# Wide attention: a second addition of exponentials on GpSimd and VectorE, and memsets behind the first norm

## What was changed

The pair sums of each head get one more addition, block 0 plus block 1: on GpSimd for heads 0 and 1, two pair additions later, and on VectorE for heads 2 and 3, in the middle of its maxima. The row sums then read one block for each head, four matmuls for eight. The memsets of the k buffers start when the first four normalised tiles are written, and TensorE waits for them at the first step that reads those rows, no longer before its first instruction. The last group has no pair additions in either kernel.

```diff
--- before.py
+++ after.py
@@ -821,8 +821,11 @@
                                 "pair_done", "pv_done", "o_copied"))
         sums_done, l_turned, recip_done, r_done, o_done, y_ready, y_added = (
             ph.sem(k) for k in ("sums_done", "l_turned", "recip_done", "r_done", "o_done", "y_ready", "y_added"))
+        quad_done = ph.sem("quad_done")
+        pool_quad_done = ph.sem("pool_quad_done")
+        ON_POOL, ON_DVE = 2, 2
         S_BANK, ST_BANK, PV_BANK, PROJ_BANK, Y_BANK = 0, 3, 5, 6, 7
         RS = 3
 
@@ -867,6 +870,7 @@
             @block.gpsimd
             def _(pool):
 
+                pool.wait_ge(xn_done, TB)
                 for r in range(RQ):
                     pool.memset(k4[r][KROWS:KROWS + 2].bitcast(F32), -1.0).then_inc(set_up, 1)
                 pool.wait_ge(set_up, RQ + 1)
@@ -919,6 +923,10 @@
                                 wait(pool, sums_done, n - 1)
                             pool.tensor_tensor(e_pair[:, j, :, :], e[r][:, j, 0:2, :], e[r][:, j, 2:4, :], ALU.add
                                                ).then_inc(pair_done, 1)
+                            if j >= 2:
+                                pool.wait_ge(pair_done, HG * (n - 1) + j - 1)
+                                pool.tensor_tensor(e_pair[:, j - 2, 0, :], e_pair[:, j - 2, 0, :],
+                                                   e_pair[:, j - 2, 1, :], ALU.add).then_inc(pool_quad_done, 1)
                     if st.has(5):
                         n = st.n(5)
                         pool.wait_ge(o_copied, n)
@@ -977,7 +985,6 @@
 
             @block.tensor
             def _(pe):
-                pe.wait_ge(set_up, RQ + 1)
                 pe.wait_ge(wide.loaded, 16 * wide.LOADS)
 
                 def turn_x(batch):
@@ -1062,10 +1069,11 @@
                 def sums(st):
                     n = st.n(4)
                     if n < NG:
-                        pe.wait_ge(pair_done, HG * n)
+                        pe.wait_ge(quad_done, ON_DVE * n)
+                        pe.wait_ge(pool_quad_done, ON_POOL * n)
 
                     pe.wait_ge(o_copied, n)
-                    blocks = 2 if n < NG else TB
+                    blocks = 1 if n < NG else TB
                     for kb in range(blocks):
                         for j in range(HG):
                             src = e_pair[:, j, kb, :] if n < NG else e[st.slot(4, 2)][:, j, kb, :]
@@ -1091,6 +1099,8 @@
                         pe.wait_ge(loaded[st.slot(1, RQ)], 16 * 6 * st.use(1, RQ))
                     if st.has(3):
                         pe.wait_ge(row_loaded[st.slot(3, RQ)], 16 * 4 * st.use(3, RQ))
+                        if st.n(3) == 1:
+                            pe.wait_ge(set_up, RQ + 1)
                     for j in range(HG):
                         for b in range(TB):
                             if st.has(1):
@@ -1219,6 +1229,12 @@
                     dve.reciprocal(r_tok[:], r_sb[:].rearrange("p (c b) -> p c b", b=32)[:, :, 0]
                                    ).then_inc(recip_done, 1)
 
+                def add_quad(st, j):
+
+                    dve.wait_ge(pair_done, HG * (st.n(4) - 1) + j + 1)
+                    dve.tensor_tensor(e_pair[:, j, 0, :], e_pair[:, j, 0, :], e_pair[:, j, 1, :], ALU.add
+                                      ).then_inc(quad_done, 1)
+
                 def turn_r(st):
                     n = st.n(5)
                     dve.wait_ge(recip_done, n)
@@ -1316,6 +1332,10 @@
 
                                 dve.wait_ge(xp_ready, st.i + 1)
                                 normalise(dve, g.x_all, g.mean_var, g.rstd, st.i + 2, xn, xn_done)
+                            if (j, qb) == (1, 3) and st.has(4) and st.n(4) < NG:
+                                add_quad(st, 2)
+                            if (j, qb) == (2, 2) and st.has(4) and st.n(4) < NG:
+                                add_quad(st, 3)
                             if (j, qb) == (3, 1) and st.c == 5 and st.has(5):
                                 add_bias(st)
                             if (j, qb) == (3, 2) and st.has(4):
```

## What the kernel has to compute

```python
def _L0_attn_b_ref(x, w_qkv, w_out, b_out, ln_gamma, ln_beta):
    ...
    q, k, v = (qkv[0], qkv[1], qkv[2])
    dots = jnp.einsum('bhnd,bhmd->bhnm', q, k) * scale
    attn = jax.nn.softmax(dots, axis=-1)
    out = jnp.einsum('bhnm,bhmd->bhnd', attn, v)
    out = jnp.transpose(out, (0, 2, 1, 3)).reshape(b, n, HEADS * DIM_HEAD)
    out = out @ w_out + b_out
    mu = jnp.mean(out, axis=-1, keepdims=True)
    var = jnp.mean((out - mu) ** 2, axis=-1, keepdims=True)
    out = (out - mu) / jnp.sqrt(var + EPS) * ln_gamma + ln_beta
    return out
```

## The kernel as it stood

| | before |
|---|---|
| time, median of 3 runs | 3944.31 us (3942.08 to 3945.25) |
| span of the profiled execution | 3937.9 us |
| PE busy | 3409.9 us (87%) |
| DVE busy | 3005.3 us (76%) |
| ACT busy | 2470.1 us (63%) |
| POOL busy | 1247.9 us (32%) |
| stretch 1600 to 1900 us: PE, DVE, ACT, POOL busy | 293.20, 217.18, 178.54, 188.68 us |
| the same stretch: DMA share, TensorE clock | 0.68, 1.00 |
| L1303, VectorE's maxima, mean of one | 681 ns |
| L1182, exponentials, mean of one | 599 ns |
| L920, GpSimd's pair additions, mean of one | 2378 ns |

### One profiled run, no edit

How to read it: one execution, slowest core, us unless ns; L and a number is a source line. 1 busy time by engine, 2 the same in 40 slices (tenths; PEclk the granted TensorE clock), 3 DMA queues, 4 the chain that set the end, 5 groups by cost and what they waited for, 6 DMA issues and landing times. The chain is left out here.

```text
span 3937.9 us, 57523 instructions
## 1 busy us (share of the span) xinstructions
PE 3409.9 (87%) x18424; PEld 2101.7 (53%) x18424; DVE 3005.3 (76%) x6990; ACT 2470.1 (63%) x4540; POOL 1247.9 (32%) x990
## 2 busy tenths in 40 slices
PE   6888888787976999999999997879799999968875
PEld 3555555565753555555555554657466666643433
DVE  7999999756875776777777774668778888759994
ACT  4888888645742555556556554457379999852325
POOL 1000000144532665665665664445400000030111
PEclk9999999988996999999999998889899999988877
DMA  4222212113336666666666661134332222210000
GB/s 138 54 46 53 52 34 31 32 45 102 138 133 81 87 88 86 84 87 89 82 88 89 85 86 21 50 111 138 116 107 48 37 40 48 31 36 0 1 1 22
DMA packets 206308, 265.33 MB, mean 67 GB/s; under 512 B 95749, under 2 KB 107334, under 8 KB 205883
## 3 DMA queue, kind: packets, MB, share of 16 engines
q1 hardware_dynamic: 196282, 240.66, 34.6%
q0 software_dynamic: 9728, 20.99, 1.6%
HBM read 102.77 MB, written 57.08 MB: 41 GB/s over the span
## 5 line engine op out<-in xcount | busy, mean ns | idle before, releaser
L1303 DVE TENSOR_REDUCE at_b_top<-ps 128x1 f32<-128x512 f32 x1024 | 661.8, 681 | 344.2 <-PE ps L1034 343.5
L1182 ACT ACTIVATE at_b_e<-ps 128x512 f32<-128x512 f32 x1024 | 581.9, 599 | 476.8 <-PE ps L1046 464.4
L649 ACT ACTIVATE at_a_e<-at_a_logits,at_a_neg_top 128x512 f32<-128x512 f32 x1024 | 656.2, 716 | 120.7 <-DVE at_a_neg_top L709 119.0
L920 POOL TENSOR_TENSOR at_b_e_pair<-at_b_e 128x1024 f32<-128x1024 f32 x252 | 594.3, 2378 | 398.3 <-PE ps L1072 395.6
L569 PE MATMUL ps<-at_a_in_k,at_a_in_q 96*128 96x512 f32 x1024 | 476.2, 490 | 144.4 <-DVE at_a_clipped L677 118.6
L1034 PE MATMUL ps<-at_b_k,at_b_q 96*128 96x512 f32 x1024 | 499.5, 493 | 32.6 <-DMA at_b_k<-at_b_k_hi 25.6
L1046 PE MATMUL ps<-at_b_q,at_b_k 98*128 98x512 f32 x1024 | 424.5, 418 | 16.0 <-ACT at_b_e L1182 14.8
L705 DVE CUSTOM_DVE_ANT_0 at_a_logits<-ps,at_a_in_strip 128x512 f32<-128x512 f32 x512 | 340.7, 689 | 84.0 <-PE ps L569 33.2
L569 PEld LDWEIGHTS ps<-at_a_in_k,at_a_in_q 96*128 96x128 f32 x1024 | 184.5, 190 | 356.9 <-DVE at_a_clipped L677 209.4
L514 POOL COPY at_a_v<-at_a_in_v_all 128x128 f32<-128x128 f32 x64 | 34.8, 549 | 1062.5 <-PE ps L592 1062.5
L677 DVE TENSOR_SCALAR at_a_clipped<-ps 128x512 f32<-128x512 f32 x512 | 352.7, 689 | 20.2 <-PE ps L569 19.1
(11 more groups left out here) (338 smaller groups left out, 6513.1 us busy)
## 6 DMA issues: line engine op xcount, KB each, us to landing
moe_stage<-in_moe_w SPq DMA_DIRECT2D x46, 768.0 KB, 4.2
at_b_q<-at_b_q_hi SPq DMA_DIRECT2D x124, 256.0 KB, 5.7
at_b_k<-at_b_k_hi SPq DMA_DIRECT2D x124, 256.0 KB, 7.3
at_b_q<-at_b_q_lo SPq DMA_DIRECT2D x62, 256.0 KB, 7.6
at_b_k<-at_b_k_lo SPq DMA_DIRECT2D x62, 256.0 KB, 8.0
slot_rows<-empty_slots SPq DMA_DIRECT2D x44, 288.0 KB, 5.4
moe_xg<-slot_rows SPq DMA_DIRECT2D x44, 288.0 KB, 4.5
at_a_in_q<-q_hi SPq DMA_DIRECT2D x128, 64.0 KB
```

What stands on the lines that cost most here:

```text
L649: act.activation(e[:, j, qb, :], logits[:, j % 2, qb, :], ACT.Exp, bias=neg_top[:, j % 2, qb:qb + 1]).then_inc(exp_done, 1)
L920: pool.tensor_tensor(e_pair[:, j, :, :], e[r][:, j, 0:2, :], e[r][:, j, 2:4, :], ALU.add).then_inc(pair_done, 1)
L1182: act.activation(e[r][:, j, b, :], g.ps[:, shifted_bank(n, b), :], ACT.Exp).then_inc(exp_done, 1)
L1303: dve.tensor_reduce(top[:, t, j, qb:qb + 1], g.ps[:, bank, :], AX_X, ALU.max).then_inc(max_done, 1)
```

## Timing with the edit

The kernel now needs 0.58% more time.

| | before | after |
|---|---|---|
| time, median | 3943.19 us (4 runs, 3939.39 to 3945.25) | 3965.84 us (4 runs, 3961.9 to 3967.86) |
| ratio to before | | 1.0058 (95% interval 1.0046 to 1.0071) |
| span of the profiled execution | 3937.9 us | 3966.1 us |
| PE, DVE, ACT, POOL busy | 3409.9, 3005.3, 2470.1, 1247.9 us | 3382.4, 3148.0, 2472.2, 1415.2 us |

The change made the kernel 22.7 us slower. TensorE has 28 us less to do by the profile, VectorE 143 us more and GpSimd 167 us more. The spans of the two profiled executions differ by 28.2 us, since that of the kernel after is the slowest of its four and that of the kernel before lies at the fast end of its own.

A forecast was written before the change was run, and what follows sets the result against it. The prediction took the steady steps to be bound by a loop through the DMA, the last k load, though TensorE was busy about 98%. Its terms: 3944 - 4 - 6 + 3 = 3937 us; it predicted 3936 us, 3906 to 3943 us.

The forecast's parts named there:

- A step waits for the last k load, so halved row sums give nothing in seven steps of eight: Steady steps: about 0.96 us of row sums saved per step only lengthens TensorE's wait for the same k landing; no gain.
- Each eighth step, where TensorE also turns x, gains 0.6 us: Steady stretch: only the seven or so eighth steps gain from halved row sums, about 0.6 us each, 4 us in all.
- The memsets behind the norm save 6 us: Start: with memsets behind the norm, TensorE could begin near 1185.7 instead of 1191.74, 6 us saved.
- VectorE's additions take 0.7 us and fall into the slack: Steady steps: VectorE's two additions, about 0.7 us each, come after the k split and fall into the slack.
- GpSimd's longer chain costs 3 us in the drain: Drain: two GpSimd additions of about 1.2 us lengthen two steps by 2.4 us, less 0.96 us of sums; 3 us lost.
- The way to slower that I named: Steady steps: VectorE's and GpSimd's additions hold each other up, scores slip 0.4 us a step, about 3960 us; slower 0.10.

## Looking back

### Why the prediction was wrong

The prediction was 3936 us (its own sum gives 3937), 3906 to 3943 us, with a chance of 0.50 of a gain and 0.10 of a loss; the kernel took 3965.84 us, against 3943.19 us before.

**The main cause.** GpSimd's two second additions make its chain 2.6 us longer in every step (two of 1.29 us), and while GpSimd runs one of its large additions or its scaling of the output, VectorE's scaling of y and its additions stand still. In one step of eight, the scaling step, in which VectorE also scales y, this hits VectorE where it is full: the scaling of y takes 2.3 to 2.6 us for 1.1, two additions 1.38 and 1.30 us for 0.68, the maxima come late, TensorE stands still for over a microsecond, and in some of these steps its clock falls from 2.4 to 1.2 GHz. Those seven steps took 21.0 us each for 18.6, 17 us in all, and the drain (the layer's end, from its 63rd step on), where GpSimd sets the pace, 10 us more. Without GpSimd's second additions, VectorE's kept, the kernel took 3942.4 us; with the second additions of both engines left out of that one step in eight it took 3946.2 us. With all additions made, but GpSimd's put behind the scaling of y in that step, the scaling steps were back at 18.57 us, and the step behind them took 20.5 us instead.

**"A step waits for the last k load, so halved row sums give nothing in seven steps of eight": right on the load, wrong on the price.** With half of the row sums left out and nothing added, the kernel took 3949.9 us against 3942.6 us. The saved 0.85 us a step became waiting, but the prediction took waiting to be free. TensorE's clock fell ten times behind such waits (granted 0.53 behind one of 1.08 us), and the projection at the head of the next load's chain then took 1.91 us for 1.02. The ten steps with a fall took 19.64 us in the mean, the fifty without one 18.64 us, as before. The term that the prediction had as 0 was a loss of 7 us.

**"Each eighth step, where TensorE also turns x, gains 0.6 us": wrong.** These steps, right behind the scaling steps, took 18.66 us for 18.54 with half the sums left out, and 18.72 us after the whole change.

**"The memsets behind the norm save 6 us": right.** That move alone took the kernel to 3934.2 us from 3942.6, and the way from the layer's first normalisation to the first score of its third step to 47.2 us from 53.5.

**"VectorE's additions take 0.7 us and fall into the slack", and GpSimd's have no term outside the drain: the step that failed.** The size of 0.7 us holds only when GpSimd is idle. Beside GpSimd's instructions they took 1.61 us in the mean. The term that was missing is the larger part: for GpSimd's second additions the prediction charged the steady steps nothing and gave no reason. With VectorE's additions left out and GpSimd's kept, the scaling steps still took 20.15 us, 1.6 of the 2.4 us that each had lost, with the scaling of y held as before; with GpSimd's left out and VectorE's kept, they took 19.48 us. In most steps there was slack for all of it: the 47 ordinary steps took 18.75 us for 18.66. The scaling step has none, and I had looked at ordinary steps and at the turning of x, not at the one in which VectorE and GpSimd hand y to each other. The row that could have warned me was among those I had read: four normalisations took 3.77 us beside GpSimd's memsets. I read it as a price of the memsets, and not as one that GpSimd's other instructions can charge to VectorE.

**"GpSimd's longer chain costs 3 us in the drain": mechanism right, size wrong.** It cost 9.9 us. I counted two steps and only GpSimd's own time; the last three steps, from one step's row sums to the next's, took 18.1 to 19.1 us each, where they had taken 14.1 to 17.0 us, and there the additions of both engines lengthen each other. Without GpSimd's second additions the drain took 88.0 us, as before the change. The timeline of the last of these steps in the changed kernel has 2.82 us for a pair addition of 2.38 us, 1.74 us for VectorE's 0.68 us, and 1.71 us for GpSimd's scaling of 1.28 us (start us, us, engine, line, operation):

```profile
2432.95 2.82 POOL L924 TENSOR_TENSOR at_b_e_pair<-at_b_e 128x1024 f32<-128x1024 f32 x1
2435.73 1.25 POOL L928 TENSOR_TENSOR at_b_e_pair<-at_b_e_pair 128x512 f32<-128x512 f32 x1
2435.80 1.74 DVE L1235 TENSOR_TENSOR at_b_e_pair<-at_b_e_pair 128x512 f32<-128x512 f32 x1 [2.26 <-POOL at_b_e_pair L924]
2436.95 1.71 POOL L936 TENSOR_TENSOR at_b_o_norm<-at_b_o_sb,at_b_r_sb 128x512 f32<-128x512 f32 x1
```

**The way to slower that I named** (the two engines hold each other up, the maxima slip, 3960 us) was the one that came, at a chance of 0.10. It came not as 0.4 us in each step but as 2.4 us in one of eight. That its 3960 us lie near the measured 3965.84 us is in part luck, as the drain's 10 us and the falls of the clock were not in it.

Of the seven scaling steps of the changed kernel, five with a fall of the clock in them took 21.0 to 22.6 us, two without one 20.1 and 19.8 us. By that, late maxima alone are some 1.4 us a step (19.97 less 18.58), ten of the 17 us, and the clock the other seven. That is worked out from one execution; no run kept the clock up in the changed kernel, so the share stays an estimate.

### What to carry to other kernels

Find out what closes the loop of a pipelined step before pricing what is taken out of it: with the step bound by a load issued earlier, 0.85 us less work a step on the engine that was 98% busy gave nothing, and the kernel became 7 us slower, all of it in the steps in which TensorE's clock fell behind the waiting. When work goes to GpSimd, price each VectorE instruction that will run beside it, above all those that read two SBUF tensors, and do it in the rarest and fullest step, not in the typical one. A rise of four normalisations from 1.1 to 3.8 us beside GpSimd's memsets, seen once in a trace, is a warning for the whole kernel.

### What the runs showed of the hardware that was not expected

- A VectorE addition of two SBUF tensors of 512 columns took 0.68 us alone, 1.1 to 1.8 us when it began under one of GpSimd's additions or scalings, and 2.92 us where a second GpSimd instruction followed the first. GpSimd's small instruction on 128x4 numbers, 1.04 us long, did not hold it: with GpSimd's second additions left out, 14 additions began under one 0.1 us after its start and took 0.68 us. GpSimd is held in turn when VectorE is first: 1.59 us for 1.27 in its addition to y, 2.82 us for 2.38 in a pair addition. The maxima, which read PSUM, took 681 ns before and 679 ns after.
- The scaling of y, which has one SBUF tensor as input, is held too: 2.6 us for 1.11 for four tiles in four steps of seven, with the whole delay on the first tile (1.85 us for 0.34), and 2.3 us in the other three. The Trainium skill, page "SBUF — State Buffer", section "Who interferes with whom", names `tensor_scalar` among the instructions that can take the pair of ports shared with GpSimd; the trace agrees.
- TensorE's granted clock fell to 0.50 behind single waits from 0.87 us upwards, in a stretch in which it was 93% busy (975 of 1050 us after the change), but not behind most waits of that length: TensorE was idle so long 41 times between 1280 and 2370 us, for ten falls, and the scaling step with waits of 1.38 and 1.17 us kept 1.05 us for its projection. Before the change no idle time there was over 0.9 us, and the clock did not fall. Why one wait is followed by a fall and another is not stays open.
